# Masks as row-tiled matmuls, a re-planned order of the last stage, and matmuls that nobody reads in TensorE's gaps

## The chip, the cores and the metric

The kernel runs on the eight cores of one Trainium2 chip, four to a die. Each core computes four batches of the output for itself, and there is no exchange between cores. The metric is the device time in microseconds of the slowest core. PE is the matmul engine, DVE, ACT and POOL are the vector, scalar and GpSimd engines, and SP issues the transfers.

## What is computed

x has 32 batches of 256 tokens by 128 channels, adj a 0/1 matrix of 256 by 256 per batch. Four blocks follow one another, each on a normalised x and added to x:

```
x = x + gated_conv_gnn(norm(x), adj)      # conv of 17 taps, messages, gates
x = x + recurrence(norm(x))               # 30 steps: h += .01 tanh h; silu; norm; matmul
x = x + attention_gnn(norm(x), adj)       # att = sigmoid(q k^T * scale), times adj, degree norm
x = x + expert_attention(norm(x))         # per head h and expert e, causal:
#   scores[e] = q[e] k^T * sqrt(32) + causal;  att = softmax(scores);  out[e] = att v
#   mixed = sum_e gate[e] * out[e];  u = norm(mixed + resid);  fx = fc2(relu(fc1 u)) ...
```

The residual of the expert block takes one head from each of the first four batches of the whole input, so every core carries these four shared batches through the first three blocks beside its own four: eight graph batches per core, and four expert batches.

## The kernel before

The program has three stages with a barrier of all engines between them: stage_gated_conv, stage_recurrent (a software pipeline of 30 rounds over 8 groups), and stage_attentions, which holds the last two blocks. A stage's end is a block end, where the last engine is waited for.

keep_busy (L202) issues matmuls whose result nobody reads, into a bank that is free: DRAIN = 28 behind the first stage, FILL = 28 ahead of the recurrence.

**The last stage** has no loop over batches. Each engine has a list of small operations, and for n in range(STEPS_ALL) it walks this list. graph(n - a, op) issues op for graph batch n - a, if there is such a batch; head(...) does so for the four shared batches of the residual; own(n - a, op) for expert batch (n - a) / 3, every third step. The number a and the place in the list make the order in which an engine's instructions are issued. Each engine runs strictly in that order; semaphores make it wait for others.

**Graph batch g on PE:** turn_x (transpose), project_qk, project_lin, score, turn_adj, degree_rows, degrees, result, turn_result. ACT copies and takes the sigmoids (sigmoid0, sigmoid1), DVE multiplies by adj (weigh0, weigh1) into p_kv's readers, POOL takes the powers and scales (degree_root, scale_lin).

**Expert batch b on PE:** turn_own, multiply_own, keys_values, queries, then six jobs maxima(b, 0..5), each for a pair of heads, into the two banks p_max = p_s[:, 0:2]. DVE's reduce_max must have read them before the next job may write. DVE splits the maxima (split_high, split_low), PE turns them (turn_maxima), ACT keeps them (keep_topT). Then six jobs weights(b, 0..5) into p_t = p_s[:, 2:4], each read by ACT's exp (weigh_keys) before the next. values0/1 and sums0/1 multiply by v and sum the weights. Then gate, turn_gate, turn_values; DVE's gate_logits, gate_softmax, products, mix, add_resid, stats_u, scale_u; PE's turn_fx, first_fc, second_fc; DVE's mask_fc2, stats_fc, scale_fc; PE's turn_fout, final_gate; DVE's final_logits and leave, and the store.

**The causal masks.** Scores of future keys get -1e30 added. Maxima jobs do that behind their products, weights jobs of the diagonal ahead of theirs, each with two matmuls of the whole array, ident16 against a triangle (below or above) that is broadcast over the experts:

```python
for k, h in pair_heads:
    last = pe.matmul(p_max[:, k, :]...[:, :, width - P:width], ident16[:, :],
                     below[:, :]...broadcast_to([P, count, P]), start=False, stop=True, ...)
```

The products around them are row-tiled: a head has 32 channels, so its matmul uses the 32 rows of the array at tile_position=(h * HD, 0), and the two heads of a pair run beside each other. Of the six maxima jobs, the first two take all four experts of 128 keys, the others two experts of 256 keys. Of the six weights jobs four are on the diagonal and have a mask.

In the order before, turn_own(0) comes two steps after result(7), maxima(0,0) in step 23, weights(0,0) in step 26. The last batch's final_gate comes in step 45.

Of the kernel before, what the change touches and what calls it, by code (L numbers as in the profile page):

```python
# [12 lines left out]
P = 128  # L13
# [13 lines left out]
H = 4  # L27
HD = D // H
E = 4
# [178 lines left out]
DRAIN, FILL = 28, 28  # L208
# [529 lines left out]
def stage_recurrent(nc, d, c):  # L738
# [8 lines left out]
    with ExitStack() as ctx:  # L747
# [66 lines left out]
        def _(pe):  # L814
# [25 lines left out]
            rounds(turn)  # L840

# [86 lines left out]
def stage_attentions(nc, d, c, out):  # L928
# [9 lines left out]
    JOBS = len(ROUNDS) * PAIRS  # L938
    LINS = 4
    AHS = 3  # L940
    G = J * H
    with ExitStack() as ctx:
# [43 lines left out]
        kv, qT = sb("kv", [P, 2, 2 * N]), sb("qT", [P, 2, E, N])  # L986
        qu, qr = sb("qu", [P, 2, E, N], F32R), sb("qr", [P, 2, E, N], F32R)
# [21 lines left out]
        names = ("xn_ready xT_psum xT_ready qk_psum qk_ready lin_psum lin_ready s_psum att0_ready att1_ready adj_psum "  # L1009
# [53 lines left out]
        STEPS_ALL = 48  # L1063
# [16 lines left out]
        def _(pe):  # L1080
            def turn_x(g):
                pe.wait_ge(s["xn_ready"], g + 1)
                after(pe, s["lin_ready"], g)
                for j in range(J):
                    last = pe.transpose(p_x[:, j * P:(j + 1) * P], xn[:, g % 2, j, :], ident[:, :])
                last.then_inc(s["xT_psum"], 1)

            def project_qk(g):
                pe.wait_ge(s["xT_ready"], g + 1)
                after(pe, s["degree_ready"], g - 2)  # L1090
                for n in range(2):
                    last = pe.matmul(p_in[:, n * N:(n + 1) * N], w[:, 1 + n, :], xT[:, g % 2, :], start=True, stop=True)  # L1092
                last.then_inc(s["qk_psum"], 1)

# [8 lines left out]
            def score(g):  # L1103
                pe.wait_ge(s["qk_ready"], g + 1)
                if g == 1:
                    pe.wait_ge(s["att1_ready"], 1)
# [8 lines left out]
            def turn_adj(g):  # L1115
                pe.wait_ge(adj_loaded[g % 2], 16 * (g // 2 + 1))
                if g == 1:
                    pe.wait_ge(s["ah0_ready"], 1)
                if g == 7:
                    pe.wait_ge(s["ah0_ready"], 7)  # L1120
                after(pe, s["ah1_ready"], g)
# [28 lines left out]
            def result(g):  # L1150
                pe.wait_ge(s["lin_dis_ready"], g + 1)
                if g >= 4:
                    after(pe, s["y_ready"], g)
# [8 lines left out]
            def turn_head(k):  # L1162
                pe.wait_ge(s["heads_xn_ready"], k + 1)
                after(pe, s["heads_sT_ready"], k)
# [4 lines left out]
            def multiply_head(k):  # L1169
                pe.wait_ge(s["heads_xT_ready"], k + 1)  # L1170
                pe.matmul(p_y[rows_of(k), N:2 * N], w_hl[:, rows_of(k)], heads_xT[:, k % 2, :], start=True, stop=True,
                          tile_position=(0, k * HD), skip_group_check=True).then_inc(s["heads_s_psum"], 1)

            def return_heads(_):
                pe.wait_ge(s["heads_sT_ready"], B_HEAD)
                pe.wait_ge(s["prod_ready"], 2)
# [4 lines left out]
            def turn_own(b):  # L1181
                pe.wait_ge(s["exn_ready"], b + 1)
                if b == 3:
                    pe.wait_ge(s["g_low"], 1)
# [4 lines left out]
            def multiply_own(b):  # L1189
                pe.wait_ge(s["exT_ready"], b + 1)  # L1190
                pe.matmul(p_in[:, N:2 * N], w_hl, exT[:, :], start=True, stop=True).then_inc(s["sx_psum"], 1)
# [16 lines left out]

            def maxima(b, i):
# [14 lines left out]
                for k, h in pair_heads:  # L1224
                    last = pe.matmul(p_max[:, k, :].rearrange("p (e c) -> p e c", e=count)[:, :, width - P:width],  # L1225
                                     ident16[:, :], below[:, :].rearrange("p (o c) -> p o c", o=1).broadcast_to(
                                         [P, count, P]), start=False, stop=True, skip_group_check=True)
# [9 lines left out]
            def weights(b, i):  # L1237
# [8 lines left out]
                if frm == to:  # L1246

                    for k in range(2):
                        pe.matmul(p_t[:, k, :].rearrange("p (e c) -> p e c", e=E), ident16[:, :],  # L1249
                                  above[:, :].rearrange("p (o c) -> p o c", o=1).broadcast_to([P, E, P]),  # L1250
                                  start=True, stop=False, skip_group_check=True)
# [33 lines left out]
            def values0(b):  # L1285
                pe.wait_ge(s["weighed"], b * JOBS + PAIRS)
                if b >= 2:
                    after(pe, s["prod_ready"], 2 * b)
                weighed_values(b, (0,)).then_inc(s["v0_psum"], 1)

            def sums0(b):
                pe.wait_ge(s["weighed"], b * JOBS + PAIRS)
                if b == 1:
                    pe.wait_ge(s["heads_done"], 1)
                weight_sums((0,)).then_inc(s["s0_psum"], 1)

            def values1(b):
                pe.wait_ge(s["weighed"], (b + 1) * JOBS)
                if b == 3:
                    pe.wait_ge(s["out0_ready"], 4)  # L1300
# [6 lines left out]
            def gate(b):  # L1307
                pe.wait_ge(s["out0_ready"], b + 1)
                pe.wait_ge(s["out1_ready"], b + 1)
                if b <= 2:  # L1310
                    after(pe, s["topT_ready"], b + 2)
# [5 lines left out]
            def turn_gate(b):  # L1317
                pe.wait_ge(s["sums_kept"], b + 1)
                pe.wait_ge(s["gateT_ready"], b + 1)
                for k, source in enumerate((sumsT, gateT)):  # L1320
# [46 lines left out]
            for n in range(STEPS_ALL):  # L1367
                own(n - 34, first_fc)
                graph(n - 12, result)
                own(n - 28, values0)  # L1370
                own(n - 25, maxima, 3)
                graph(n - 11, degrees)
                own(n - 36, turn_fout)
                own(n - 26, turn_maxima)
                own(n - 27, weights, 1)
                own(n - 28, weights, 4)
                own(n - 36, final_gate)
                own(n - 29, sums1)
                own(n - 28, sums0)
                graph(n - 9, score)  # L1380
                own(n - 21, turn_own)
                own(n - 24, maxima, 1)
                own(n - 25, maxima, 4)
                own(n - 28, weights, 5)
                own(n - 22, keys_values)
                own(n - 25, maxima, 5)
                own(n - 34, second_fc)
                own(n - 27, weights, 2)
                own(n - 29, gate)
                graph(n - 12, turn_result)  # L1390
                own(n - 30, turn_values)
                head(n - 24, multiply_head)
                own(n - 21, multiply_own)
                own(n - 33, turn_fx)
                own(n - 28, values1)
                graph(n - 8, project_qk)
                own(n - 26, weights, 0)
                own(n - 29, turn_gate)
                graph(n - 8, project_lin)
                own(n - 24, maxima, 2)  # L1400
                own(n - 27, weights, 3)
                graph(n - 9, turn_adj)
                graph(n - 10, degree_rows)
                head(n - 23, turn_head)
                own(n - 22, queries)
                if n == 30:
                    return_heads(0)
                graph(n - 7, turn_x)
                own(n - 23, maxima, 0)

        @block.scalar
        def _(act):
# [7 lines left out]
            def leaky_qk(g):  # L1420
# [3 lines left out]
                               alpha=0.01).then_inc(s["qk_ready"], 1)  # L1424

# [117 lines left out]
            for n in range(STEPS_ALL):  # L1543
                own(n - 30, weigh_keys, 4)
                own(n - 25, keep_q)
                own(n - 29, weigh_keys, 2)
                own(n - 24, keep_sx)
                own(n - 35, keep_fx)
                graph(n - 12, keep_xT)
                head(n - 26, keep_head_s)  # L1550
                graph(n - 13, sigmoid0)
                own(n - 31, keep_sums)
                own(n - 29, weigh_keys, 3)
                graph(n - 12, leaky_qk)
                own(n - 31, keep_gate)
                own(n - 28, weigh_keys, 0)
                own(n - 30, weigh_keys, 5)
                graph(n - 12, leaky_lin)
                if n == 32:
                    keep_resid(0)  # L1560
                own(n - 35, relu_fc1)
                graph(n - 13, sigmoid1)
                own(n - 37, keep_fout)
# [523 lines left out]
```

## Time and profile before

| | us |
|---|---|
| median of 3 runs | 682.35 (681.45 to 707.19) |
| profiled execution | 682.3, span 680.3 |
| spans of its cores | 673.7 (core 4) to 680.3 (core 6), mean PE clock 0.928 to 0.938 |
| last stage, first instruction | 440.8 |
| PE / DVE / ACT / POOL busy | 614.0 / 492.0 / 361.7 / 351.7 |

The page and the views show the slowest core, core 6, unless another is named. The clock is the share of full speed that PE was granted; the records have 1.00 (2.4 GHz) and 0.50 (1.2 GHz), and a mean between them over a longer stretch. Matmuls overlap, so the start of one group to the start of the next is its cost, and the printed duration includes a tail.

### The profile page before, as it was taken

To read this page: it belongs to the slowest core of one execution; us is meant where nothing else is said; L and a number is where in the kernel's file an instruction comes from. 1 tells how busy PE (TensorE), PEld (TensorE's weight loads), DVE (VectorE), ACT (ScalarE), POOL (GpSimd) and SP (SyncE) were. 2 spreads that over 40 slices of the span, in tenths; PEclk is the share of its full clock that TensorE was granted. 3 is DMA by queue.
4 is the path that set the end of the run, shared out by engine and by line. 5 is a ranking of instruction groups with operands and counts; after the bars stand their busy time and mean duration, and the time that the engine had idled before them with its cause. 6 is when DMAs were issued, how large, how long until landed. Compare 5 with 4: busy or idle time off the path is not lost. (4 is left out here: it accounts for less than half of the span.)

```text
span 680.3 us, 13073 instructions; the slowest of 8 cores (673.7 to 680.3 us)
## 1 busy us (share of the span) xinstructions
PE 614.0 (90%) x4421; PEld 432.3 (64%) x4422; DVE 492.0 (72%) x1587; ACT 361.7 (53%) x988; POOL 351.7 (52%) x598
## 2 busy tenths in 40 slices
PE   2989999998999999999999999699967899999932
PEld 1768888886677777777777777466634456555421
DVE  4544544445999999999999999826777457577573
ACT  1213332223898989898988898356622243342210
POOL 2431121112899999999999999704795011201211
PEclk9989999999999999999999999869976599998855
DMA  7120000000000000000000000011100000000000
GB/s 202 35 53 16 17 16 1 1 1 0 2 1 2 1 1 1 2 1 2 1 1 2 1 1 1 1 47 48 33 1 0 0 2 1 2 2 1 9 9 16
DMA packets 11191, 9.14 MB, mean 13 GB/s; under 512 B 3061, under 2 KB 10614, under 8 KB 11126
## 3 DMA queue, kind: packets, MB, share of 16 engines
q1 hardware_dynamic: 10624, 8.29, 4.3%
q8 instruction: 37, 0.61, 0.4%
q14 instruction: 28, 0.23, 0.1%
q10 hardware_dynamic: 502, 0.01, 0.0%
HBM read 7.77 MB, written 0.52 MB: 12 GB/s over the span
## 5 line engine op out<-in xcount | busy, mean ns | idle before, releaser
L800 POOL TENSOR_TENSOR r_scale<-r_spread,minus_half 128x2 f32<-128x2 f32 x240 | 169.4, 706 | 27.7 <-DVE r_spread L915 15.5
L835 PE MATMUL r_p_z<-ffn_w,r_hT 128*128 128x128 f32 x960 | 170.8, 300 | 0.0
L835 PEld LDWEIGHTS r_p_z<-ffn_w,r_hT 128*128 128x128 f32 x960 | 125.1, 190 | 28.8
L60 DVE BATCH_NORM_STATS2 r_bn<-r_h 128x6 f32<-128x256 f32 x240 | 103.4, 431 | 5.4
L853 ACT ACTIVATE r_t<-r_p_z 128x256 f32<-128x256 f32 x232 | 89.1, 384 | 26.0 <-PE r_p_z L835 7.8
L857 ACT ACTIVATE r_h<-r_h 128x256 f32<-128x256 f32 x240 | 98.3, 410 | 0.0
L824 PE MATMUL r_p_hT<-ident,r_h 128*128 128x128 f32 x480 | 93.5, 277 | 1.9 <-POOL r_h L806 1.9
L910 DVE SCALAR_TENSOR_TENSOR r_h<-r_t,r_p_z 128x256 f32<-128x256 f32 x232 | 93.3, 402 | 0.0
L867 ACT ACTIVATE r_hT<-r_p_hT 128x256 f32<-128x256 f32 x240 | 90.7, 378 | 2.9 <-PE r_p_hT L824 2.9
L806 POOL TENSOR_SCALAR r_h<-r_h,r_scale 128x128 f32<-128x128 f32 x210 | 78.9, 376 | 0.0
L897 DVE TENSOR_SCALAR r_h<-r_h,r_scale 128x128 f32<-128x128 f32 x240 | 74.0, 308 | 0.4 <-POOL r_scale L800 0.4
L833 PE MATMUL r_p_z<-ffn_bias,ones 3*128 3x256 bf16 x240 | 66.6, 278 | 0.3
L824 PEld LDWEIGHTS r_p_hT<-ident,r_h 128*128 128x128 f32 x480 | 58.5, 142 | 8.6 <-ACT r_h L862 5.5
L1975 POOL TENSOR_TENSOR t_norm_rstd<-t_norm_var,minus_half 128x8 f32<-128x8 f32 x8 | 13.7, 1721 | 83.7 <-DVE t_norm_var L1786 83.7
L915 DVE TENSOR_SCALAR r_spread<-r_bn 128x2 f32<-128x2 f32 x240 | 51.8, 216 | 0.1
L83 POOL TENSOR_TENSOR rstd<-var,minus_half 128x2 f32<-128x2 f32 x24 | 17.4, 728 | 59.6 <-DVE var L77 59.6
L833 PEld LDWEIGHTS r_p_z<-ffn_bias,ones 3*128 3x128 bf16 x240 | 21.6, 90 | 40.4 <-ACT r_hT L867 34.3
L1507 ACT ACTIVATE t_weights<-t_p_s 128x1024 f32<-128x1024 f32 x24 | 24.6, 1024 | 42.0 <-PE t_p_s L1261 41.9
L1683 DVE TENSOR_REDUCE t_top<-t_p_s 128x4 f32<-128x1024 f32 (+1 forms) x24 | 29.3, 1222 | 23.0 <-PE t_p_s L1225 23.0
L197 PE MATMUL g_p_conv<-g_h1u,g_w2u 128*128 128x256 f32 x136 | 41.1, 302 | 0.0
L198 PE MATMUL g_p_conv<-g_h1r,g_w2u 128*128 128x256 f32 x136 | 39.8, 292 | 0.0
L199 PE MATMUL g_p_conv<-g_h1u,g_w2r 128*128 128x256 f32 x136 | 39.7, 292 | 0.0
(313 smaller groups left out, 1095.7 us busy)
## 6 DMA issues: line engine op xcount, KB each, us to landing
g_adj<-in_adj SPq DMA_DIRECT2D x8, 256.0 KB, 3.4
t_adj<-in_adj SPq DMA_DIRECT2D x8, 256.0 KB, 3.1
x<-in_x SPq DMA_DIRECT2D x8, 128.0 KB, 7.4
g_w<-in_conv SPq DMA_DIRECT2D x1, 576.0 KB, 9.1
g_w<-in_conv SPq DMA_DIRECT2D x1, 512.0 KB, 8.1
out<-x SPq DMA_DIRECT2D x4, 128.0 KB, 1.8
g_w<-in_wih SPq DMA_DIRECT2D x1, 384.0 KB, 9.7
w_late<-in_w_late SPq DMA_DIRECT2D x1, 322.0 KB
```

Source lines behind the costliest of these rows:

```text
L60: return dve.bn_stats(six, two_tiles.rearrange("p t d -> p d t"))
L800: pool.tensor_tensor(scale[:, g, :], spread[:, g, :], c["minus_half"][:, 0:TG], ALU.pow)\
L806: pool.tensor_scalar(h[:, g, a, :], h[:, g, a, :], scale[:, g, a:a + 1], 1.0, ALU.mult, ALU.mult)\
L824: last = pe.transpose(p_hT[:, m % TURNED_BANKS, a, :], h[:, g, a, :], ident[:, :])
L833: pe.matmul(bank, c["ones3"][:, :], bias3, start=True, stop=False, skip_group_check=True)
L835: last = pe.matmul(bank[:, a, :], hT[:, g, a, :], w[:, :], start=False, stop=True, skip_group_check=True)
L853: act.activation(t[:, g, :, :], source, ACT.Tanh).then_inc(tanh_done, 1)
L857: act.activation(h[:, g, :, :], h[:, g, :, :], ACT.Silu).then_inc(silu_done, 1)
L867: act.activation(hT[:, g, :, :], p_hT[:, m % TURNED_BANKS, 0:TG, :], ACT.Copy).then_inc(copied, 1)
L897: dve.tensor_scalar(h[:, g, a, :], h[:, g, a, :], scale[:, g, a:a + 1], 1.0, ALU.mult, ALU.mult)\
L910: dve.scalar_tensor_tensor(h[:, g, :, :], t[:, g, :, :], 0.01, source, ALU.mult, ALU.add)\
L915: dve.tensor_scalar(spread[:, g, :], bn6[:, g, 2::3], D * LN_EPS, None, ALU.add)\
```

## The change

1. *Fills.* LEAVE = 16 fills behind the recurrence's last product. In the last stage 124 more, in blocks of 2 to 23, at given steps of PE's list: 4 in step 4, 48 in steps 11 to 18 (between the last graph batches and the first weights job), 4 in steps 28 and 29, 11 in step 32, 28 in step 34, 6 in step 35 and 23 in step 37. Each is one matmul of 512 bf16 columns, ident16 against pick.
2. *Masks.* In graph batch 0, behind project_qk, spread_masks lays the two triangles out so that each head's 32 rows hold a 32-row slice of them, four slices beside each other; ACT copies that to SBUF (late), and score(0) waits for the copy. A mask is then 4 slices x 2 heads = 8 row-tiled matmuls, each of 32 columns per expert.
3. *Order.* The lists of all four engines have new offsets and a new order; STEPS_ALL goes from 48 to 46. Graph batches start at step 2 in place of 7 and are one step shorter, turn_own(0) stands in step 13 ahead of result(7), maxima(0,0) in step 16, weights(0,0) in step 18, final_gate(3) in step 37. In the end DVE's order is: products(3), mask_fc2(2), stats_fc(2), mix(3), centre_fc(2), add_resid(3), stats_u(3), scale_fc(2), centre_u(3), scale_u(3), final_logits(2), leave(2). Before it was: products(3), mix(3), mask_fc1(2), leave(1), mask_fc2(2), stats_fc(2), add_resid(3), and on.
4. *Waits.* Those that guard shared banks are moved to fit the new order; turn_x(g) now waits for lin_ready g - 1 in place of g.

```diff
+            keep_busy(pe, p_hT[:, 0, :, :], c["ident16"][:, :], c["pick"][:, :, :], LEAVE)
...
+        late = sb("late", [P, 2, PARTS, P], BF16)
...
+            def spread_masks():
+                for n, source in enumerate((above, below)):
+                    for part in range(PARTS):
+                        for h in range(H):
+                            last = pe.matmul(p_s[rows_of(h), n, part * P:(part + 1) * P], ident16[:, rows_of(part)],
+                                             source[:, :], start=True, stop=True, tile_position=(0, h * HD),
+                                             skip_group_check=True)
+                last.then_inc(s["late_psum"], 1)
...
+                if g == 0:
+                    act.wait_ge(s["late_psum"], 1)
+                    act.activation(late[:, :, :, :].rearrange("p n k c -> p n (k c)"), p_s[:, 0:2, :], ACT.Copy)\
+                       .then_inc(s["late_ready"], 1)
...
+                for part in range(PARTS):
+                    at = width - P + part * HD
+                    for k, h in pair_heads:
+                        r = rows_of(h)
+                        last = pe.matmul(p_max[:, k, :].rearrange("p (e c) -> p e c", e=count)[:, :, at:at + HD],
+                                         late[r, 0, part, :], unit_rows(r, count), start=False, stop=True,
+                                         tile_position=(h * HD, 0), skip_group_check=True)
...
+                own(n - 17, maxima, 4)
+                own(n - 20, weights, 5)
+                graph(n - 2, project_qk)
+                own(n - 18, weights, 0)
+                if n == 11:
+                    pe.wait_ge(s["att0_ready"], 8)
+                    keep_busy(pe, p_s[:, 0, :], ident16[:, :], pick[:, :, :], 3)
```

## Rows read from the trace of the kernel before

**Rows 1.** The page, 40 slices of the span: granted PE clock in tenths
```profile
PEclk9989999999999999999999999869976599998855
```

**Rows 2.** Windows of the last stage: stretch, length, busy us (count) per engine, PE clock
```profile
503.00:540.70 37.70, 27.94 (x116) 16.62 (x113) 23.17 (x59) 6.46 (x14) 16.81 (x22) 0.59 0.00 0
540.70:622.00 81.30, 79.98 (x923) 46.34 (x921) 53.52 (x110) 32.81 (x49) 13.84 (x8) 1.00 0.01 2
622.00:637.00 15.00, 14.30 (x118) 7.74 (x117) 6.46 (x19) 5.01 (x8) 0.00 (x0) 0.66 0.04 10
637.00:680.30 43.30, 18.79 (x145) 11.40 (x143) 25.89 (x92) 5.29 (x14) 8.61 (x5) 0.61 0.03 10
```

**Rows 3.** The same view, ahead of two falls of the clock
```profile
617.50:622.50 5.00, 4.52 (x42) 2.61 (x40) 4.14 (x14) 2.28 (x4) 1.75 (x1) 1.00 0.01 3
642.00:646.50 4.50, 2.86 (x26) 1.92 (x18) 4.14 (x15) 1.32 (x4) 1.88 (x1) 1.00 0.00 0
```

**Rows 4.** The same view of core 2
```profile
541.00:557.50 16.50, 16.50 (x108) 8.05 (x107) 4.27 (x4) 4.07 (x6) 0.00 (x0) 0.50 0.00 1
```

**Rows 5.** The recurrence's first fills: ns min/median/max, first and last start
```profile
L205 PE MATMUL r_p_z<-pick,ident x27: 377/379/379, 164.3 to 169.9; 128*128 128x512 bf16 x27
```

**Rows 6.** Timeline, PE at half clock: start, us, work; the columns of rows 7 too
```profile
632.12 1.03 PE L1249 MATMUL t_p_s<-above,ident 128*128 128x512 bf16 x2
```

**Rows 7.** Timeline of PE, graph batches: first turn of x, three results
```profile
441.54 0.69 PE L1085 MATMUL t_pair<-ident,t_xn 128*128 128x128 f32 x2 [4.78 <-DVE t_xn L1579]
...
465.29 1.07 PE L1131 MATMUL t_pair<-t_ah,t_lin_dis 128*32 128x256 f32 x16
...
471.80 1.07 PE L1131 MATMUL t_pair<-t_ah,t_lin_dis 128*32 128x256 f32 x16
...
478.30 1.07 PE L1131 MATMUL t_pair<-t_ah,t_lin_dis 128*32 128x256 f32 x16
```

**Rows 8.** Timeline of PE, sums1 of the last batch
```profile
639.90 1.93 PE L1279 MATMUL t_pair<-t_weights,to_row 128*32 128x128 f32 x64
```

**Rows 9.** The page, costliest groups: busy, mean ns, idle before and its releaser
```profile
L1507 ACT ACTIVATE t_weights<-t_p_s 128x1024 f32<-128x1024 f32 x24 | 24.6, 1024 | 42.0 <-PE t_p_s L1261 41.9
L1683 DVE TENSOR_REDUCE t_top<-t_p_s 128x4 f32<-128x1024 f32 (+1 forms) x24 | 29.3, 1222 | 23.0 <-PE t_p_s L1225 23.0
```

**Rows 10.** Timeline of PE: result(7), maxima(0,0), maxima(0,5), weights(0,0)
```profile
507.04 1.93 PE L1131 MATMUL t_pair<-t_ah,t_lin_dis 128*32 128x256 f32 x16 [2.76 <-POOL t_lin_dis L1935]
...
519.66 0.66 PE L1220 MATMUL t_p_s<-t_ku,t_qu 32*128 32x128 f32 x8 [1.72 <-DVE t_qu L1675]
...
534.94 0.79 PE L1220 MATMUL t_p_s<-t_ku,t_qu 32*128 32x256 f32 x4
...
542.09 0.60 PE L1249 MATMUL t_p_s<-above,ident 128*128 128x512 bf16 x2
```

**Rows 11.** Timeline of PE at full clock: masks between row-tiled matmuls
```profile
551.63 0.39 PE L1225 MATMUL t_p_s<-below,ident 128*128 128x256 bf16 x2
551.95 0.40 PE L1255 MATMUL t_p_s<-t_topT,pick 32*128 32x128 bf16 x8
552.16 0.47 PE L1261 MATMUL t_p_s<-t_qu,t_ku 32*128 32x512 f32 x2
...
554.68 0.59 PE L1249 MATMUL t_p_s<-above,ident 128*128 128x512 bf16 x2
555.21 0.40 PE L1255 MATMUL t_p_s<-t_topT,pick 32*128 32x128 bf16 x8
```

**Rows 12.** Timeline of DVE: the last batch's mix and add_resid
```profile
650.16 0.43 DVE L1768 TENSOR_TENSOR t_mixed<-t_half 128x256 f32<-128x256 f32 x1
...
655.32 0.42 DVE L1776 TENSOR_TENSOR t_u<-t_mixed,resid 128x256 f32<-128x256 f32 x1
```

**Rows 13.** Windows, the last batch's PE work from turn_fx to final_gate
```profile
661.50:674.50 13.00, 5.53 (x16) 3.20 (x16) 5.10 (x19) 1.34 (x4) 1.75 (x1) 0.50 0.04 11
```

**Rows 14.** Timeline of PE, turn_fout of the last batch; idle before it in brackets
```profile
672.07 0.69 PE L1357 MATMUL t_p_kv<-ident,t_fout 128*128 128x128 f32 x2 [5.18 <-DVE t_fout L1808]
```

More of the change, by code:

```diff
@@ L1246, in weights @@
                 if frm == to:
[L1248 to L1251, printed above, removed]
+                    for part in range(PARTS):
+                        for k, h in pair_heads:
+                            r = rows_of(h)
+                            pe.matmul(p_t[:, k, :].rearrange("p (e c) -> p e c", e=E)[:, :, rows_of(part)],
+                                      late[r, 1, part, :], unit_rows(r, E), start=part == 0, stop=False,
+                                      tile_position=(h * HD, 0), skip_group_check=True)
                 for e in range(E):
@@ L1367, in _ @@
             for n in range(STEPS_ALL):
[L1368 to L1405, printed above, removed]
@@ L1406, in _ @@
[L1406 to L1409 removed]
+                if n == 34:
+                    pe.wait_ge(s["top_ready"], 24)
+                    keep_busy(pe, p_s[:, 0, :], ident16[:, :], pick[:, :, :], 23)
+                if n == 37:
+                    pe.wait_ge(s["top_ready"], 24)
+                    keep_busy(pe, p_s[:, 0, :], ident16[:, :], pick[:, :, :], 21)
+                own(n - 28, turn_fout)
@@ new lines, in _ @@
+                graph(n - 6, result)
+                own(n - 21, sums1)
+                graph(n - 3, score)
+                if n == 15:
+                    pe.wait_ge(s["att1_ready"], 8)
+                    keep_busy(pe, p_s[:, 2, :], ident16[:, :], pick[:, :, :], 4)
+                head(n - 15, multiply_head)
+                own(n - 20, values0)
+                own(n - 19, weights, 2)
+                if n == 17:
+                    pe.wait_ge(s["att1_ready"], 8)
+                    keep_busy(pe, p_s[:, 2, :], ident16[:, :], pick[:, :, :], 4)
@@ L1411, in _ @@
+                graph(n - 6, turn_result)
+                own(n - 20, sums0)
         @block.scalar
@@ L1914, in _ @@
-                own(n - 32, mask_fc2)
-                own(n - 31, mask_fc1)
+                own(n - 27, final_logits)
+                graph(n - 7, next_stats)
+                own(n - 17, split_low)
+                graph(n - 8, next_shift)
+                graph(n, enter)
+                own(n - 21, gate_logits)
+                own(n - 27, leave)
+                own(n - 22, products)
+                own(n - 15, reduce_max, 1)
+                graph(n - 6, norm_y)
+                own(n - 21, gate_softmax)
@@ new lines, in _ @@
+                graph(n - 4, degrees)
+                own(n - 26, centre_fc)
+                own(n - 24, mask_fc1)
+                own(n - 23, add_resid)
+                own(n - 14, cut_k)
+                own(n - 16, reduce_max, 3)
+                own(n - 23, stats_u)
+                own(n - 26, scale_fc)
+                own(n - 14, cut_q)
+                own(n - 25, mask_fc2)
+                own(n - 25, stats_fc)
+                own(n - 16, reduce_max, 4)
+                own(n - 20, outputs1)
```

265 lines of the change are left out of this document (164 added, 101 removed).

## Prediction

> **What bounds the kernel now.** I read the slices of the page first. The granted clock is at 8 or 9 tenths or more up to slice 26 (17 us each), then 6 in slice 27, 7, 6, 5 in slices 30 to 32, 9 in the next four, and 8, 8, 5, 5 at the end [rows 1]. The last stage, 440.8 us to the end of the span at 680.3 us, is therefore where TensorE (PE) runs slow. The stretches of that stage [rows 2] show three regimes. From 503 to 540.7 us PE is busy 27.9 of 37.7 us at a clock of 0.59; this is the turn from the graph batches to the expert batches, a chain of dependent steps. From 540.7 to 622 PE is busy 80.0 of 81.3 us at 1.00; there PE itself is the bound, as DVE has 53.5 and ACT 32.8 us of work. From 622 to 637 it is as busy (14.3 of 15) at 0.66, and from 637 on it has 18.8 of 43.3 us at 0.61, again a chain. Before the two falls in that region PE had not been idle long: it was busy 4.52 of the 5.0 us to 622.5, and 2.86 of the 4.5 us to 646.5, both at 1.00 [rows 3]. Core 2 sat at 0.50 for 16.5 us although PE was busy all of it [rows 4]: a fall is not soon made good, and which core meets one where is partly luck. The time is that of the slowest of eight.
>
> **The change, part by part.** The sum is made against the profiled run: span 680.3 us, and 2.0 us outside it (its time is 682.3, the median 682.35).
>
> *Fills behind the recurrence* (LEAVE). 16 matmuls of 512 columns. 27 of the same kind start between 164.3 and 169.9 us, so 0.215 us each at full clock [rows 5]; at half clock two mask matmuls of 512 columns took 1.03 with the tail of some 0.17 that each last one has, so 0.43 each [rows 6]. That is 3.4 us behind PE's last product (over at 436.8), so to 440.2; DVE and POOL leave the stage at 439.8. PE becomes the last at the barrier: +0.4 (bounds 0 and +0.4).
>
> *Entry to the graph batches.* From the first turn of x at 441.5 to the first result at 465.3 are 23.8 us [rows 7], 14 of them at 0.50. The new order issues the same operations before the first result, plus spread_masks (32 matmuls into 32 columns of the array, about 1.0 us by the 64 of sums1, 1.93 us [rows 8]) and an ACT copy of 1024 elements (1.02 us, as ACT's exp of that size [rows 9]). The copy stands before score(0). By hand at full clock: turn 0.4, keep_xT 0.4, keys and queries 1.0, spread_masks 1.0 beside leaky_qk, copy 1.1, hops 0.3: score(0) starts 4.2 us behind the first turn. Then score 1.1, projections 1.75, adj 0.55, four fills 0.85 and a wait for leaky_lin(0) of 0.5. From turn_x(2) PE has two steps' work without result and turn_result. A step is 6.50 us (471.80 to 478.30), a result 1.0 [rows 7], its turn 0.3, so 10.4, and one more turn 0.4. Sum 19.7, so -4.1. At half clock the extras cost instead: +1.5. The fills of LEAVE end 1.7 us before the first turn, and the start of the stage waits a lot, so I expect the clock to fall once here: I take -2.
>
> *Graph batches 0 to 7.* PE's work per step is the same, 6.50 us while all streams run; the last three steps are set by POOL in either order. I take 0, bounds -1 and +1.
>
> *From result(7) to weights(0,0).* 507.04 to 542.09 is 35.05 us [rows 10]. In three pieces: result(7) to maxima(0,0) 12.6; maxima(0,0) to maxima(0,5) 15.3; from there to the first weights 7.15. First piece at full clock: result 1.05, yT 0.5, turn 0.4, multiply_own 0.6 (now with no turn_own and keep_own between, 1.1 less), sxT with two fills and turn_head(0) in its place 0.8, keys_values 1.05, queries 1.85, keep_q 1.1, cut_q 0.85: 8.2, so -4.4. Second: a rung is DVE's maximum (1.22 us [rows 9], on which PE's clock has no hold), 0.43 + 0.21 of matmuls, and hops 0.25; with what the order puts between (turns, fills of 0.4 to 1.3) I count 2.35 x 5 = 11.75, so -3.55. Third: maxima 0.75, maximum 1.25, queries(1) 1.9, its turn 0.25, topT 0.45: 4.6, so -2.55. All -10.5. With one stretch at half clock in it I take -8. The other bound is -1: half clock throughout.
>
> *Masks in row tiles.* Before, each masked job has two full-array matmuls. In a weights job these take 554.68 to 555.21, 0.53 us, for 1024 columns; a maxima job of four experts moves as many, so the same; one of two experts takes 551.63 to 551.95, 0.32 [rows 11]. The new ones are 8 matmuls of 32 rows; the nearest row is L1255, of the same 32x128 shape in bf16 on two row groups, whose eight take 0.21 (551.95 to 552.16) [rows 11]. So 0.32 saved in each of 16 weights jobs (5.1) and 6 maxima jobs (1.9) and 0.11 in 12 (1.3), those of batch 0 being in the rung above: -8.3. Those 12 jobs move 64 columns instead of 128, so their eight could cost 0.11 instead of 0.21; I take 0.21 as L1255 looks bound by issue (26 ns each). If the new eight cost twice L1255's, the saving is 2 us.
> The Trainium skill (TensorEngine Tiling (Array Packing), Instruction Overhead) puts some 60 cycles on each matmul however few its columns, an estimate of 25 ns at 2.4 GHz and 0.20 us for eight; by it the 64-column jobs cost as much as the 128-column ones, by halving the row the sum would be 1.3 us lower.
>
> *The middle otherwise.* The 622 to 633 us stretch ran at half clock because weights(3,*) have no maxima beside them. The order now has gate(2), first_fc(1) and four fills there. At full clock it is 3.4 us shorter. Shorter jobs also expose waits: a weights job waits for ACT's exp (1.02 + 0.1), a maxima job for DVE (1.23 + 0.1). Other work stands between most of them, but I charge +2; and +2 for a half-clock stretch on the slowest core (core 2's 16.5 us would cost up to 8). From weights(0,0) to the end of sums1(3): -8.3 - 3.4 + 2 + 2 = -7.7, bounds -12 and -2.
>
> *The end.* 641.8 to 680.3, 38.5 us. add_resid(3) stood behind mask_fc2(2) and stats_fc(2) and ran at 655.32, 13.5 us behind sums1(3), though mixed(3) was there at 650.6 [rows 12]. Laying DVE's new order out by hand (gate_logits 1.8, leave 1.5, softmax 0.9, products 1.3, mask_fc2 0.9, stats 0.8, mix 1.1, centre 0.4, and what waits between) puts it at 11.4: -2.1. From it to turn_fx(3) 4.85 in place of 6.2: -1.4. The PE pieces of the last chain, all at 0.50, are 5.53 us [rows 13]; at full clock some 3.1: -2.4. 72 fills of 0.21, 15.3 us, lie in PE's 24.4 idle us; the blocks of 23 and 21 (4.9 and 4.5) before turn_fout wait behind nothing shorter than the 5.18 us seen there [rows 14]. At half clock the 23 take 9.9 and turn_fout(2) is late by 4. Full sum -5.9, I take -4.5, bounds -6 and +3.
>
> Sum: +0.4 - 2 + 0 - 8 - 7.7 - 4.5 = -21.8; 680.3 - 21.8 + 2.0 = 660.5, so **660 us**.
>
> **Rivals.**
> *A, the clock is not held.* Light fills do not lift a clock that is down (PE at 0.50 was 16.5 us fully busy). For it: [rows 4]; against: the fills are the densest kind and stand in nearly every gap. Then masks (-6.3 with the new waits) and order (-1.1 in the turn, -2.1 in the end) remain: -9.5, **673 us**.
> The Trainium skill (TensorE: Matmul & The Clock Gate, Part 4: PE-mode transpose) says a transpose doesn't count as PE being busy for the clock; by it the stretches of turns stay light and A gains weight. No row here separates transposes out.
> *B, the new order stalls in the middle*, some 1.5 us a batch where a wait falls ahead of ready work: 660 + 6, **666 us**. For: two single-buffered loops, ACT's and DVE's. Against: idle time between 540.7 and 622 was 1.3 us, and values, queries and sums are spread between the jobs.
> *C, slower: fills ahead of late work.* At half clock the 48 in the turn take 20.5 us against 9.8 idle there [rows 2], 10.7 over; the 72 in the end 31 against 24.4, 6.5 over. Less A's gain of 9.5: +8, **690 us**. It decides once some 70% of the 120 fills run at half clock (a mean above 0.36 us each, that is 34.2 idle + 9.5 over 120). Each dense block works against that.
>
> **How the numbers follow.** Forecast 0.60, A 0.18, B 0.15, C 0.07. The range, 649 to 675, reaches from nearly all bounds of gain together to A. Faster by over 2% (about what a measurement can tell from no change) is below 668.7: forecast, B and that edge of A: 0.78. Within 2%: A less its better edge: 0.16. Slower: 0.06.
>
> **What the profile will show.** Right: L1261 follows the masks by 0.2 us and no 128-row mask remains; a batch of the middle takes some 23.5 us in place of 25.8; clock 1.00 in most of the turn, rungs of 2.3 us; add_resid(3) 11 to 12 us behind sums1(3); slices 30 to 32 of the page's clock at 8 or more. Wrong: half-clock stretches over the fills, turn_fout right behind fills with fout long ready, ACT or DVE waits before L1261 and L1220 in the middle, or a stage start later than 441.3.

## Result, and the profile after

| | before | after |
|---|---|---|
| median, us (lowest to highest), 8 runs each | 685.16 (681.45 to 709.14) | 678.12 (674.95 to 705.07) |
| ratio after / before | | 0.9919, 95% interval 0.9892 to 0.9946 |
| profiled execution, us | 682.3, span 680.3 | 676.85, span 674.8 |
| spans of the cores | 673.7 to 680.3 | 664.0 to 674.8 |
| mean PE clock of the cores | 0.928 to 0.938 | 0.951 to 0.968 |

The change gained 0.8%, some 5.5 us, where 22 were predicted. The measured time lies above the whole range. In some executions, whatever the kernel, the cores of one die run at a lower clock and the time is some per cent longer: medians and ranges hold these, the ratios leave them out.

The page's clock line shows that what was hoped for came in the turn and in the end, and that something else came between them: slices 31 to 37 (17 us each) now have 8, 8, 5, 8, 5, 9, 8, where [rows 1] had its lows at 27 to 32 and at the end.
```profile
PEclk9999999999999999999999999989998858598998
```
The windows of core 6, the slowest: entry, turn, five stretches of the middle, its last piece, end (columns as in [rows 2]).
```profile
440.40:460.40 20.00, 18.79 (x177) 12.51 (x177) 7.75 (x16) 13.62 (x22) 2.46 (x3) 0.91 0.17 54
501.70:530.10 28.40, 24.73 (x180) 13.83 (x180) 19.75 (x38) 7.57 (x17) 10.17 (x12) 0.94 0.01 1
533.60:560.60 27.00, 26.31 (x227) 15.86 (x227) 9.63 (x11) 6.44 (x9) 1.23 (x2) 0.50 0.00 1
560.60:570.90 10.30, 9.55 (x166) 7.21 (x166) 6.03 (x9) 4.98 (x8) 3.05 (x2) 1.00 0.01 2
570.90:591.40 20.50, 20.50 (x190) 13.34 (x188) 10.13 (x20) 4.68 (x6) 0.00 (x0) 0.50 0.00 1
591.40:618.80 27.40, 25.02 (x411) 16.51 (x406) 23.19 (x56) 10.05 (x15) 6.96 (x4) 1.00 0.01 2
618.80:625.60 6.80, 6.80 (x76) 3.68 (x66) 3.74 (x10) 2.06 (x4) 1.75 (x1) 0.51 0.00 0
625.60:642.20 16.60, 16.31 (x243) 10.20 (x238) 12.83 (x44) 6.21 (x9) 3.51 (x2) 1.00 0.04 10
642.20:675.00 32.80, 24.01 (x126) 12.30 (x126) 20.30 (x73) 4.28 (x13) 5.64 (x3) 0.92 0.04 13
```
From 533.6 to 591.4 us PE is busy 56.4 of 57.8 us, yet 47.5 of these run at 0.50. Before, 540.7 to 622 had been at 1.00 throughout [rows 2]. Read by busy share alone, the middle looks perfect; only the clock column tells.

The milestones of PE on core 6 answer to [rows 7, 10]: first turn of x, result(0), result(7), maxima(0,0), maxima(0,5), weights(0,0).
```profile
440.35 0.44 PE L1088 MATMUL t_pair<-ident,t_xn 128*128 128x128 f32 x2 [1.49 <-DVE t_xn L1675]
...
460.44 0.85 PE L1140 MATMUL t_pair<-t_ah,t_lin_dis 128*32 128x256 f32 x12
...
501.66 0.64 PE L1140 MATMUL t_pair<-t_ah,t_lin_dis 128*32 128x256 f32 x8 [0.51 <-POOL t_lin_dis L2031]
...
510.99 0.44 PE L1240 MATMUL t_p_s<-t_ku,t_qu 32*128 32x128 f32 x4 [0.15 <-DVE t_qu L1771]
...
525.50 0.50 PE L1240 MATMUL t_p_s<-t_ku,t_qu 32*128 32x256 f32 x4
...
530.11 0.40 PE L1273 MATMUL t_p_s<-ident,t_late 32*128 32x128 bf16 x8
```

What follows in the timeline is where the clock fell: maxima(1,0), its mask, the turn of batch 2's input, the masks of weights(0,1).
```profile
531.79 0.66 PE L1240 MATMUL t_p_s<-t_ku,t_qu 32*128 32x128 f32 x8 [0.31 <-issue]
532.26 0.43 PE L1248 MATMUL t_p_s<-ident,t_late 32*128 32x128 bf16 x8
534.29 0.69 PE L1201 MATMUL t_p_in<-ident,t_exn 128*128 128x128 f32 x2 [1.60 <-DVE t_exn L1675]
534.91 0.61 PE L1273 MATMUL t_p_s<-ident,t_late 32*128 32x128 bf16 x8
535.32 0.63 PE L1279 MATMUL t_p_s<-t_topT,pick 32*128 32x128 bf16 x8
```
PE waits 1.60 us for DVE's exn; the clock falls in that wait, and PE runs at half rate after it. The two later falls on this core, at 570.9 and 618.8 us, come some 3 and 1 us behind the ends of two other waits for DVE:
```profile
568.01 0.44 PE L1201 MATMUL t_p_in<-ident,t_exn 128*128 128x128 f32 x2 [0.75 <-DVE t_exn L1675]
...
617.48 0.28 PE L1256 MATMUL t_p_in<-ident,top 128*128 128x128 bf16 x2 [2.38 <-DVE top L1793]
```
The first is the turn of batch 3's input, where there was no wait before; in all PE is idle for 5.3 us of the middle, against 2.1 before. At full clock, the eight matmuls of a weights mask cost 0.24 us (564.49 to 564.73) where the two full-array ones took 0.53 [rows 11]:
```profile
564.49 0.40 PE L1273 MATMUL t_p_s<-ident,t_late 32*128 32x128 bf16 x8
564.73 0.39 PE L1279 MATMUL t_p_s<-t_topT,pick 32*128 32x128 bf16 x8
...
612.96 0.29 PE L1248 MATMUL t_p_s<-ident,t_late 32*128 32x64 bf16 x8
613.18 1.92 PE L1293 MATMUL t_pair<-t_weights,t_kv 128*32 128x512 f32 x16
```
The last two lines are a maxima job of two experts: its eight take 0.22 us.

The 5.5 us of span, by milestones of core 6 in both kernels (the last column is the prediction's own). "Middle" begins here, and in all that follows, at the first pick matmul of weights(0,0), and ends with sums1(3).

| piece | before | after | difference | predicted |
|---|---|---|---|---|
| up to the first turn of x | 441.5 | 440.4 | -1.2 | +0.4 |
| first turn of x to result(0) | 23.8 | 20.1 | -3.7 | -2 |
| result(0) to result(7) | 41.8 | 41.2 | -0.5 | 0 |
| result(7) to weights(0,0), the turn | 35.6 | 28.7 | -6.9 | -8 |
| middle | 99.2 | 111.8 | +12.6 | -7.7 |
| end, from sums1(3) | 38.5 | 32.6 | -5.9 | -4.5 |

The middle is 20 us off. The first piece differs in sign, but it spreads over the cores by more than that (438.0 to 442.1 before, 440.4 to 443.5 after); the medians of the eight, 440.4 and 441.0, differ by +0.6, near the +0.4. The other four went the predicted way.

### The profile page after: what moved, and what is told of

Its sections match the earlier page's. It is cut to its first block and busy times, and to the rows that moved or that the text cites. A ratio compares the mean times of both kernels' runs of the same rounds, so it can differ in the third digit from the quotient of the medians.

```text
span 674.8 us, 13902 instructions; the slowest of 8 cores (664.0 to 674.8 us)
## 1 busy us (share of the span) xinstructions
PE 631.8 (94%) x4834; PEld 445.5 (66%) x4834; DVE 496.3 (74%) x1587; ACT 362.1 (54%) x989; POOL 352.9 (52%) x598
```

## Experiments

Theory 1: in the middle the full-array masks were part of what kept the granted clock up; with row tiles it is not lifted once fallen, and falls even where PE hardly waits. Theory 2: the new order's waits, above all the one at 533 us, drop the clock, whatever the masks are. Theory 3: the fills did the harm.

The middle on all cores, kernel by kernel. Each ratio is to the kernel before in the same session.

| kernel | middle, fastest to slowest core, us | its clock | ratio to before |
|---|---|---|---|
| before | 99.2 to 106.8 | 0.95 to 0.87 | |
| after | 101.3 to 111.8 | 0.85 to 0.76 | 0.9919 |
| old_masks | 101.6 to 109.2 | 0.93 to 0.86 | 0.9888 |
| masks_only | 106.5 to 113.4 | 0.78 to 0.73 | 1.0114 |
| no_fills | 99.6 to 104.8 | 0.86 to 0.80 | 0.9986 |
| order_only | 95.1 to 106.8 | 1.00 to 0.87 | 0.9992 |
| old_masks_held | 96.0 to 96.1 | 1.00 on all | 0.9752 |
| row_masks_held | 94.3 to 108.4 | 0.93 to 0.80 | 0.9832 |
| row_maxima_only | 97.3 to 106.4 | 0.95 to 0.86 | 0.9867 |
| row_weights_only | 103.7 to 105.2 | 0.88 to 0.87 | 0.9863 |
| masks_only_dense | 96.1 to 106.9 | 0.98 to 0.87 | 1.0100 |
| row_masks_held_dense | 93.2 to 106.9 | 1.00 to 0.86 | 0.9855 |
| row_maxima_held | 94.7 to 99.1 (7 cores) | 0.98 to 0.93 | 0.9811 |
| held_no_leave | 96.0 to 96.1 | 1.00 on all | 0.9832 |

**The masks alone: masks_only.** The kernel before, with these edits and unit_rows, spread_masks and ScalarE's copy as in the change:
```diff
-                    pe.matmul(p_t[:, k, :]..., ident16[:, :], above[...]..., start=True, stop=False, ...)
+                    for part in range(PARTS):
+                        for k, h in pair_heads:
+                            pe.matmul(p_t[:, k, :]...[:, :, rows_of(part)], late[r, 1, part, :], unit_rows(r, E),
+                                      start=part == 0, stop=False, tile_position=(h * HD, 0), ...)
```
(and the same for the maxima).

> The kernel before with one part of the change alone: masks in row tiles, with the 32 matmuls that spread them and ScalarE's copy ahead of score(0). The old order, no new fills. Theory 1 (row-tiled masks let the clock fall or stay down): 8 us less work, but stretches at 0.50 between 541 and 622 us where before had 1.00 over all of it; 100 us of the middle become 100 to 115, time 683 to 695. Theory 2 (the order's waits are at fault): 541 to 622 us stays at 1.00 and shortens by 6 to 8 us, time 676 to 679 with 1 us given back at the entry.

Measured: 691.97 us, ratio 1.0114 (1.0085 to 1.0144). A part that takes some 8 us of matmul work out makes the kernel 8 us slower. Windows of core 7, the slowest: the turn, then half and full clock in turns.
```profile
503.00:541.00 38.00, 28.72 (x171) 18.48 (x172) 23.93 (x60) 7.70 (x16) 16.10 (x20) 0.60 0.00 0
541.00:569.00 28.00, 27.12 (x244) 16.11 (x246) 11.16 (x12) 9.06 (x12) 2.38 (x1) 0.54 0.01 1
580.00:591.00 11.00, 10.96 (x96) 6.63 (x98) 5.42 (x10) 2.38 (x4) 0.00 (x0) 0.54 0.01 1
592.00:607.00 15.00, 14.52 (x248) 10.15 (x246) 9.17 (x25) 6.55 (x10) 4.93 (x3) 1.00 0.01 2
608.00:619.00 11.00, 11.00 (x104) 6.71 (x102) 6.34 (x13) 2.91 (x4) 0.00 (x0) 0.53 0.01 1
```
The order is that of before and there are no new fills, so neither is needed for the loss: the masks alone bring it, and theory 2 as the only cause falls. How they do it is not settled by this run, since shorter jobs also wait longer: PE waits 0.79 to 0.96 us for ACT's weights at 539 to 545 us, where the first fall comes on every core, and 0.56 us there before.

**The masks undone: old_masks.**
```diff
-                for part in range(PARTS):            # row tiles, maxima and weights
-                    ... late[r, 0, part, :], unit_rows(r, count) ...
+                for k, h in pair_heads:
+                    last = pe.matmul(p_max[:, k, :]..., ident16[:, :], below[...]..., start=False, stop=True, ...)
```

> The changed kernel with one part undone: the masks of the maxima and of the weights jobs are again two full-array matmuls each (128 rows, 512 or 256 columns). Order, fills, the spread masks and their copy stay. Theory 1 (the row-tiled masks took away what kept the granted clock up among the row-tiled products: once fallen it is not lifted in a PE that is 100% busy): the three stretches at 0.50 in the middle (27, 21 and 7 us on core 6) shrink to a few us each, weights(0,0) to the end of sums1(3) takes 98 to 101 us in place of 112, though each mask costs 0.1 to 0.3 us more, and the time is 664 to 669 us. Theory 2 (the new order's two waits in the middle, 1.6 us before exn of batch 2 and 2.4 us before mixed, drop the clock, whatever the masks are): the same stretches stay at 0.50 and the dearer masks come on top, 684 to 690 us.

Measured: 677.57 us, ratio 0.9888 (0.9784 to 0.9992), not to be told from the changed kernel, and in neither theory's range. Half of theory 1's forecast came: in the middle no core falls again once the first fall is over, at 567 us at the latest, where core 6 of the changed kernel fell at 570.9 and 618.8. The other half did not: a first fall between 533 and 543 us stays on all eight cores (14 to 31 us at 0.50), also with full-array masks, behind or in a wait of 1.3 us. Nor do full-array masks lift a fallen clock soon: three cores need 27 to 31 us, as long as in the changed kernel. Theory 1 was thus incomplete, and theory 2 right for the first fall.

**Order and fills: no_fills, order_only.** Both leave out the 24 blocks of unread matmuls, of which this is one; order_only also has the full-array masks.
```diff
-                if n == 18:
-                    pe.wait_ge(s["att1_ready"], 8)
-                    keep_busy(pe, p_s[:, 2, :], ident16[:, :], pick[:, :, :], 6)
```

> The changed kernel without its 24 blocks of unread matmuls in the last stage (124 matmuls); the 16 behind the recurrence stay. Theory 1 (and the prediction): the fills are what holds the clock in the turn and the end. Without them the turn of 28.5 us goes back by some 4, the end of 32.7 by 3 to 4, the middle stays as it is (112): 684 to 687 us. Theory 3 (the fills cost what the middle lost, a batch of them delaying work or leaving the clock worse at 533 us): the middle comes down by 5 or more and the time is 672 or less.

Measured: 682.55 us, ratio 0.9986 (0.9955 to 1.0017), a little below theory 1's numbers. The fills are worth 0.7%. On the slowest core, core 4, the turn takes 34.9 us (28.7 with fills) and the end 35.1 (32.6), some 27 us of the latter at 0.50. Theory 1 had the middle staying at 112 us, and it came down, by 7 us on the slowest core: half of theory 3 came. Its other half, a shorter time, did not, as the turn and the end lost more. Why the middle is better without the fills was not found; most of what the clock cost there (22 us, below) is left.

> The kernel before with the new order alone, in effect: full-array masks, no fills in the last stage (the spread masks, their copy and the 16 matmuls behind the recurrence are there but nobody reads them). Theory 1: the middle is at 1.00 and takes 98 to 101 us; the turn and the end gain only what the order brings (1 and 2 us): 677 to 682 us. Theory 2 (the order's waits let the clock fall in the middle): 27 us or more at 0.50 there, 686 or more.

Measured: 682.79 us, ratio 0.9992 (0.9967 to 1.0017). Six cores have the middle at 1.00 in 95.1 to 95.5 us; cores 2 and 4 fall at about 540 us and take 106.8 and 103.7, and core 2's span sets the time. The order is 4 us quicker in the middle, and one fall on one core eats it. So the time lies between the two theories' ranges. The wait for exn does not decide alone: six cores pass it at 1.00 with 1.12 to 1.31 us of it, and the two that fall have the shorter ones, 0.92 and 0.85 us. With the fills ahead of it (old_masks) all eight fall. What PE did before the wait matters, then, and what in it was not found.

**The wait at 533 us: old_masks_held, row_masks_held.** One edit, on old_masks and on the changed kernel:
```diff
+                if n == 19:
+                    keep_busy(pe, p_in[:, :], ident16[:, :], pick[:, :, :], 8)
                 own(n - 13, turn_own)
```

> The run old_masks with one thing more: 8 unread full-array matmuls (1.7 us at full clock) into p_in ahead of turn_own of batch 2, where TensorE waited 1.3 to 1.6 us for DVE's exn and the granted clock fell behind it. Theory 2a (that wait is what makes the clock fall at 533 to 542 us; full-array masks then hold it): the 14 to 31 us at 0.50 there go on most cores, the slowest core comes down by 7 to 13 us, time 664 to 670 us. Rival (the fall comes from the light stretch of the turn and ladder before, and the fills only stand ahead of work): the fall stays on some core and the time is 675 or more.

Measured: 666.72 us (665.51 to 667.73), ratio 0.9752 (0.9728 to 0.9776): the fastest version here, 2.5% below the kernel before and some 11 us below the changed one. Windows of its slowest core, core 7: turn, middle, end. Then the timeline where the wait had been, and a later wait.
```profile
503.60:534.70 31.10, 27.61 (x146) 14.37 (x146) 19.74 (x38) 8.11 (x17) 10.19 (x12) 0.89 0.00 1
534.70:630.80 96.10, 93.85 (x1122) 54.61 (x1122) 68.60 (x149) 37.36 (x54) 18.14 (x11) 1.00 0.01 3
630.80:663.50 32.70, 24.03 (x128) 12.31 (x126) 20.30 (x73) 4.30 (x13) 5.64 (x3) 0.93 0.04 13
```
```profile
536.47 0.60 PE L1245 MATMUL t_p_s<-below,ident 128*128 128x512 bf16 x2
536.92 1.89 PE L205 MATMUL t_p_in<-pick,ident 128*128 128x512 bf16 x8
538.64 0.38 PE L1201 MATMUL t_p_in<-ident,t_exn 128*128 128x128 f32 x2
538.86 0.59 PE L1268 MATMUL t_p_s<-above,ident 128*128 128x512 bf16 x2
...
608.12 0.28 PE L1253 MATMUL t_p_in<-ident,top 128*128 128x128 bf16 x2 [1.62 <-DVE top L1790]
```
The eight fills take 1.7 us, a little more than the wait of 1.3 us did. All eight cores have the whole middle at 1.00, as theory 2a foresaw, though one more wait, of 1.62 us for DVE at 608 us, is left uncovered (the last line).

> The changed kernel (masks in row tiles) with the same 8 matmuls ahead of turn_own of batch 2 and nothing else. Theory 1 (without the full-array masks the middle neither lifts nor keeps the clock, even with PE 100% busy and no wait): a stretch at 0.50 of 20 us or more stays between 533 and 600 us on most cores, time 670 to 680. Rival (the falls all follow from the one wait; the masks only decide how long a fall lasts): the middle is at 1.00 with the cheaper masks and the time is 655 to 661 us.

Measured: 673.96 us (668.52 to 681.63), ratio 0.9832 (0.9737 to 0.9927). On three cores the fall moves to 557 us or later and lasts 10 us; on core 0, the slowest, it still comes at 542, with PE busy 11.46 of the 12 us before, and again at 573. Then PE is busy all the time and stays at 0.50:
```profile
530.00:542.00 12.00, 11.46 (x127) 7.18 (x126) 7.26 (x11) 5.48 (x7) 3.07 (x2) 1.00 0.00 1
542.00:562.00 20.00, 20.00 (x180) 11.71 (x178) 6.81 (x8) 4.84 (x6) 0.00 (x0) 0.52 0.01 2
573.00:597.00 24.00, 24.00 (x209) 14.36 (x209) 11.94 (x24) 5.08 (x7) 0.00 (x0) 0.51 0.00 1
```
With the same edit the kernel with full-array masks holds on all cores, the one with row tiles on none. But the edit covers only one of the row-tiled kernel's waits: the falls at 557 to 573 us and those behind 602 us come at, or up to 3 us behind, the waits of 0.75 us for batch 3's exn and 2.37 us for top. Only the first fall of five cores, at 539 to 544 us, has no wait over 0.31 us ahead of it, while the full-array kernel passes its 1.62 us without a fall. This pair is the best sign that it is not waiting alone that counts. Row tiles with every wait covered were not run.

**Which masks: row_maxima_only, row_weights_only.** The changed kernel with one kind of mask in row tiles, the other full-array again (the diff of old_masks, one half each).

> The changed kernel with the weights jobs' masks as full-array matmuls again (16 jobs, 32 matmuls of 512 columns, +5.1 us at full clock); the maxima's masks stay in row tiles. If full-array columns are what counts for the clock, whichever job they stand in, 16 jobs of 24 + 16 keep a part: the stretches in the middle total 20 to 35 us at 0.50 on core 6's kind (51 to 55 in the changed kernel, 14 to 31 with both kinds full), time 672 to 680. If it is the weights jobs alone (row tiles there follow one another with 512-column products of 32 rows), as old_masks: 671 to 678 and 14 to 31 us.

> The changed kernel with the maxima's masks as full-array matmuls again (8 jobs of two 512-column and 16 jobs of two 256-column matmuls, +3.9 us at full clock); the weights jobs' masks stay in row tiles. If full-array columns count wherever they stand, as row_maxima_only: 20 to 35 us at 0.50 in the middle, 671 to 678 us. If the weights jobs' masks alone matter, the long stretches of the changed kernel stay (40 us or more) and the time is 680 to 684.

Measured: 676.41 us, ratio 0.9867 (0.9833 to 0.9900), and 674.34 us, ratio 0.9863 (0.9835 to 0.9890). The two are alike: the first fall stays in both (10 to 27 us), the long second one is gone in both, and only row_maxima_only keeps a piece of 3 us, on six cores, at 612 to 623 us. So it is not one kind of job that mattered; either half of the full-array masks did.

**Full-array matmuls that nobody reads, in the masks' place: masks_only_dense, row_masks_held_dense, row_maxima_held.**
```diff
                 if frm == to:
+                    keep_busy(pe, p_t[:, 0, :], ident16[:, :], pick[:, :, :], 1)
                     for part in range(PARTS):
```
masks_only_dense has this in the 16 weights jobs and the same, into p_max[:, 0, :], in the 24 maxima jobs; row_masks_held_dense is row_masks_held with it in the weights jobs alone. row_maxima_held has no such matmuls: it is old_masks_held with the maxima's masks in row tiles.

> The run masks_only (the kernel before with masks in row tiles) with one unread 512-column full-array matmul at the head of each of the 40 masked jobs, written into the job's own bank before its first product: 8.6 us of added work at full clock, about what the row tiles had saved. Theory 1b (what keeps the clock up in the middle is full-array columns, whoever reads them; the row tiles took them away): the 42 to 55 us at 0.50 between 541 and 641 us shrink to what the kernel before has there (10 to 27 us) and the time is 680 to 686, less than the 692 of masks_only although 8.6 us of work were added. Rival (the row tiles themselves pull the clock down, or the fall came of something else in that edit): the stretches stay, the added work comes on top, 700 us or more.

Measured: 689.72 us, ratio 1.0100 (1.0062 to 1.0138), against 1.0114 for masks_only. With 40 more matmuls, 8.6 us of work, the time did not rise; the clock of the middle went from 0.73 to 0.78 up to 0.87 to 0.98, as in the kernel before. The rival (700 us or more) falls. What is not separated is whether the dense matmuls count by themselves or by filling time in which PE would wait: the wait for ACT's weights is back at 0.63 us or less. The size missed: 689.7 was above the expected 680 to 686. On four cores a stretch of 17 us at 0.50 is left at 544 to 564 us, and the full work then comes on top.

> The run row_masks_held (changed kernel, 8 unread matmuls over the wait at 533 us) with one unread 512-column full-array matmul at the head of each of the 16 masked weights jobs: +3.4 us of work at full clock. Theory 1b: the clock holds in the middle; row_masks_held had 14 to 44 us at 0.50 there. Then the work is 4.9 us less than in old_masks_held (masks -8.3, fills +3.4): 661 to 665 us, the fastest version. If 16 full-array matmuls are too little (old_masks_held has 64 of 512 columns' worth), some cores keep a stretch of 10 to 20 us: 668 to 674.

Measured: 680.92 us (670.09 to 697.33), ratio 0.9855 (0.9793 to 0.9917). Cores 1, 2 and 6 do what was hoped, core 2 with a span of 653.6 us and this middle:
```profile
527.80:621.00 93.20, 88.57 (x1333) 57.37 (x1335) 68.61 (x149) 37.20 (x54) 18.13 (x11) 1.00 0.01 3
```
The other five fall at 538 to 541 us for 20 us, core 3 twice more. The second branch of the expectation came: 16 dense matmuls were not enough on every core.

> The run old_masks_held with the maxima's masks in row tiles (3.9 us less work at full clock), the weights jobs' as full-array matmuls. If the weights jobs' 32 full-array matmuls suffice once the wait at 533 us is covered: the middle at 1.00, 662 to 664 us. If not: falls of 10 us or more on some cores, 667 to 672.

Measured: 670.38 us, ratio 0.9811 (0.9778 to 0.9844), again the second branch: five cores fall for 14 us at 533 to 539 us. Core 7, left out of the table, came 38 us late to the last stage; its middle took 102.2 us with 20.5 at 0.50. The 3.9 us of maxima masks saved cost more than they bring.

**The fills behind the recurrence: held_no_leave**, on old_masks_held.
```diff
-DRAIN, FILL, LEAVE = 28, 28, 16
+DRAIN, FILL, LEAVE = 28, 28, 0
```

> The run old_masks_held without the 16 unread matmuls behind the recurrence. The prediction's step: they cost 0.4 us at the barrier and are there to hold the clock into the last stage's start. If they do: without them 10 to 17 us at 0.50 stand at the entry (438 to 455 us), as in the kernel before, and the time is 2 to 4 us longer, 669 to 671. If the shorter entry comes from the order alone: the clock there stays at 1.00 or falls 3.4 us as now, and the time is 666 to 667.

Measured: 685.77 us (669.53 to 716.32), ratio 0.9832 (0.9784 to 0.9879, from two executions) against 0.9752 with them, some 5 us. Seven cores have 10 to 17 us at 0.50 at the entry, one 7. First turn of x to result(0) takes 24.1 us on core 0 (18.7 on core 7 of old_masks_held):
```profile
440.00:458.00 18.00, 13.47 (x87) 8.47 (x91) 5.97 (x18) 6.83 (x10) 1.35 (x2) 0.53 0.15 45
443.50:467.60 24.10, 23.03 (x177) 14.91 (x177) 7.76 (x16) 13.81 (x22) 2.46 (x3) 0.71 0.15 45
```
So LEAVE, not the order, made the shorter entry. The prediction charged it 0.4 us and expected a fall at the entry in spite of it; seven of the changed kernel's eight cores have none.

## Why the prediction was wrong, step by step

**The step that failed: "The middle otherwise".** It charged +2 us for "a half-clock stretch on the slowest core" and took full-clock prices for the rest. Core 6 had 2 x (1 - 0.76) x 111.8 = 54 us at 0.50 in its middle. What the work itself did can be read at full clock: row_masks_held_dense takes 93.2 us with 16 fills of 0.215 us in it, so 89.8 without. That is 9.4 less than before (99.2); the step's sum without its charge for the clock was -8.3 - 3.4 + 2 = -9.7. By this estimate the clock took 111.8 - 89.8 = 22 us where 2 were put down; some 2 of the 22 are waits, as PE idles 5.3 us in the one middle and 3.0 on cores of the other. That one term is the miss: without it the 674.8 us span would have been some 653, and core 2 of row_masks_held_dense has 653.6.

**Why it failed.** The prediction took the clock in the middle as given, because PE was busy 80.0 of 81.3 us there at 1.00 [rows 2], and asked of each edit only how long it takes. It treated the full-array masks as cost alone. It had a row against that: core 2 sat at 0.50 for 16.5 us fully busy [rows 4], so busy time was already known not to lift the clock. Rival A used that row only for the fills, not for what the masks' removal does to the mix. And the waits: +2 us were charged for them, as lost time, and 3.2 came (5.3 idle against 2.1), but that a fall could follow on one was not counted. The one of 1.6 us at 533 us was in no hand count: the fall that all eight cores of old_masks have there went when it was covered (old_masks_held); with row tiles a fall comes without it too, in places later (row_masks_held). That the masks' removal costs clock is shown (masks_only, and back with dense matmuls in masks_only_dense); how much of it goes by the longer waits of lighter jobs, and how much by what fills the array, is open.

**Order in the middle: right.** The -3.4 us for the stretch at half clock behind 622 us came: on the six cores of order_only that hold, the middle is 3.7 to 4.1 us shorter than before. In the changed kernel three cores still fall there, for 3 to 7 us, at the wait of 2.38 us.

**Masks' price: right.** 0.24 us for eight after 0.53, and 0.22 in a job of two experts; old_masks_held to row_masks_held_dense, 96.1 to 89.8, is 6.3 us net, against the predicted 8.3 less 2 for new waits. The Trainium skill (TensorEngine Tiling (Array Packing), Instruction Overhead) puts some 60 cycles on each matmul however few its columns, an estimate of 25 ns at 2.4 GHz. The trace agrees: 27.5 ns (0.22 us over eight) for 64 columns.

**Turn: right, 1.1 us short.** The three pieces are 9.3, 14.5 and 4.6 us on core 6 against 8.2, 11.75 and 4.6 counted; the ladder is the one that was counted too short, in part by 3 us at 0.50. The full-clock sum was -10.5, -8 was taken, -6.9 came.

**Entry: better than said.** The prediction expected one fall here and took -2. One came on core 6 (clock 0.91, 20.1 us) and none on the other cores of the changed kernel; these take 18.7 us at 1.00, where 19.7 were counted, so that the full-clock sum was the better one.

**End: right, and nearer to the full sum.** add_resid(3) runs 10.9 us behind sums1(3) (11.4 predicted), the clock holds until 669.8 us, 5 us ahead of the end, the fills delay nothing: PE still idles 0.65 us before turn_fout(3). no_fills splits the gain: 38.5 to 35.1 us by the order (-3.5 counted), to 32.6 with the fills (-2.4 counted). Rows of core 6, DVE's add_resid and PE's last turns:
```profile
653.08 0.42 DVE L1872 TENSOR_TENSOR t_u<-t_mixed,resid 128x256 f32<-128x256 f32 x1
```
```profile
658.25 0.41 PE L1358 MATMUL t_p_kv<-ident,t_fx 128*128 128x128 f32 x2 [0.29 <-DVE t_f_low L1951]
...
667.26 0.44 PE L1377 MATMUL t_p_kv<-ident,t_fout 128*128 128x128 f32 x2 [0.65 <-DVE t_fout L1904]
```

**The rivals.** A (the clock is not held, 673 us) was nearest in time, but for another reason: it saw the turn and the end unheld, and these held. B (stalls in the middle, 6 us) had the place right and the price wrong: the waits cost 3.2 us by themselves, what they set off costs more. C did not happen: the 21 fills ahead of the last turn_fout took 4.70 us, 0.22 each, which is full clock.

## What to carry to other kernels

When an edit makes a PE-bound stretch lighter, ask not only what the removed matmuls cost but what they did for the granted clock: in masks_only 8 us of work saved made the middle 7 us longer where it is longest (106.8 to 113.4) and the kernel 1.1% slower. Look also for the waits that lighter jobs lay open. Read the clock column beside the busy column, on every core, since the slowest one sets the time and a fall on one of eight is enough. A short wait in front of such a stretch is worth covering with dense matmuls even if it is itself only 1.3 us: eight of them, with full-array masks, brought the ratio from 0.9888 to 0.9752, some 9 us.

## What was not expected of the hardware

A PE that is busy without a gap can stay at half clock. In the changed kernel the clock fell at 570.9 us, some 3 us behind a wait of 0.75 us and with PE busy 9.55 of the 10.3 us since it had risen, and stayed at 0.50 for 20.5 us of which PE was busy 20.5. The Trainium skill (TensorE: Matmul & The Clock Gate, Part 1: The HAM clock gate (the "warmup" mystery)) says that the clock is set by how busy PE has recently been. Busy time as the profile counts it does not carry that rule here, and the measurement decides: a fully busy PE stays at half clock, and the kernel with full-array masks passes a wait of 1.62 us at 1.00 where the one with masks in 32-row strips falls with PE busy 11.46 of 12.0 us. Whether it is rows, columns or switched cells that count was not tried. Nor was it settled why cores of the same program differ; held back by the same eight fills, three cores of row_masks_held fell at 558 to 564 us and the others at 539 to 544.

One us at 0.50 costs less than half of one. By the estimate above it is 22 over 54, 0.41; between cores of the changed kernel, 101.3 us with 30.7 at half clock and 111.8 with 54, it is some 0.45. Which parts of the work do not slow with the clock was not taken apart.
